# A delta-rule recurrence on VectorE: readouts in pairs over GpSimd's half-sums, small scalings moved to VectorE

## The chip, the cores and the metric

One core of a Trainium2 chip runs one program, a decoder layer with 32 sequences of 100 tokens and 128 channels. The metric is the device time of one execution in microseconds; the median of the runs counts.

## What is computed

The layer has three parts: a recurrent attention, a cross-attention over 1444 context rows for each sequence (16 heads of 8), and a mixture of 8 experts, with layer norms between. The change is in the first. For each sequence and each of 16 heads it keeps a state of 8 x 8 and goes over the tokens in order:

```python
def step(state, rkv):
    r_t, k_t, v_t = rkv
    pred = jnp.einsum('bhij,bhj->bhi', state, k_t)
    err = pred - v_t
    state = dec * state - et * (err[..., :, None] * k_t[..., None, :])
    n = jnp.maximum(jnp.sqrt(jnp.sum(state * state, axis=(-2, -1), keepdims=True)), 1e-08)
    state = state * jnp.where(n > max_norm, max_norm / n, 1.0)
    wkv = jnp.einsum('bhij,bhj->bhi', state, r_t)
    return (state, wkv)
```

k and v are normalised to length 1 before it; `wkv` is normalised over time and head, projected and gated behind it.

## The kernel before

**Layout.** Sequence and head group lie on the 128 partitions (32 sequences x 4 groups of 4 heads), so a state is 4 x 8 x 8 = 256 elements of each partition, and r, k, v of a token are 32 elements each in the tile `rkv`. The clipping of the norm can't set in for these decays; a test at the start takes the branch without it. In that branch the decay is folded into the operands: k is divided by a power of the decay (`pwi`), r is multiplied by one (`pw`), and the state needs no scaling in a step.

**A step** (`step`, L1238 to L1252) is five instructions of VectorE: the product of the state with the next k (L1241, `dk` and state both in SBUF), the outer product of `err` and k into `upd` in PSUM (L1243), the correction of the next `err` for this step (L1244), the new state (L1247), and the reduction that makes the next `err` (L1250). The ring `prod` has, beside the 8 products for each output, one column for -v and one for the correction, so that one reduction sums all. States alternate between two buffers. Every wait counts one semaphore, `recur`, in units of `STEPS` instructions a step.

**The readout** is shared. GpSimd multiplies the new state with r (L1050, 256 elements, into the one tile `rprod`) when the product of the following step is through; VectorE sums it at the end of the same step (`read_out`, L1229 to L1233, 256 elements to 32).

**GpSimd's small work** (L1028 to L1058) stands between these products: `scale_r` multiplies r of four tokens with the powers, `minus_v` writes -v of four tokens into the ring (L1038), each every fourth step; L1250 waits for it with `minus_v_set`.

**Preparation on VectorE.** Tokens fall into three spans (16, 32, 52 tokens). For each, `turn` (L1098) transposes the projected r, k, v as ScalarE brings them from PSUM, `sum_squares` (L1104) and `norm` (L1110 to L1129) scale k and v to length 1 and with the root of eta, and `kk_of` makes the products of neighbouring k. Span 0 is ready before the loop, span 1 is normed behind step 1, span 2 behind step 30; the turns of span 2 are hung into the steps by the table `TURN_AT`.

**What runs beside it.** TensorE goes through an order that `plan()` writes out by hand: for each of 32 sequences six groups that project keys and values of the context (`project_kv`, L513), with the late units of r, k, v and the gate between (`project`, L534). ScalarE empties them from PSUM in the same order (`follow`, L861), including the squares and roots of the spans, and SyncE's queue stores keys and values to HBM. Behind the last one TensorE posts two small matmuls (L561, L563), for which VectorE waits with `gnb_posted` before L1291; then come the group norm (L1297), the output projection (L569) and the cross-attention (L611, L625).

Of the kernel before, what the change touches and what calls it, by code (L numbers as in the profile page):

```python
# [52 lines left out]
STEPS = 6  # L53
# [21 lines left out]
ORDER = (*range(KEEP, B), *range(KEEP))  # L75

# [25 lines left out]
SUMS2_AT, NORM2_AT, KK2_AT = 23, 30, 32  # L102

# [36 lines left out]
def build(nc, xT, xT_b, ctxT, Wrkvg, mix, WoT, vec_c, bias_t, dec_in, eta_in,  # L140
          Wq, Wk, Wv, Wxo, gate_wT, gate_b, dec_all_in, headsel_in, mask_in, w1, w2, w3, b12, b3, ident_in, iota_in, out):
    with ExitStack() as ctx:
# [112 lines left out]
        nrm = view(carve(T * 8), T * 8)  # L255
# [60 lines left out]
        rprod_ready = sem("rprod_ready")  # L316
        r_scaled = sem("r_scaled")
# [81 lines left out]
        std3 = sem("std3")  # L399

# [616 lines left out]
        def _(pool):  # L1017
# [7 lines left out]
            with pool.If(may_clip):  # L1025
                pool.sem_inc(rprod_ready, T)
            with pool.Else():
                def scale_r(m):  # L1028
                    pool.wait_ge(turned, UNITS.index((0, 4 * m // CW)) + 1)
                    r4 = rkv[:, 4 * m:4 * m + 4, 0:32].rearrange("p t (h d) -> p t h d", d=D)  # L1030
                    nc.gpsimd.tensor_tensor(r4, r4, pw[:, 4 * m + 1:4 * m + 5, :].unsqueeze(3).broadcast_to(
                        [128, 4, Q4, D]), ALU.mult).then_inc(r_scaled, 1)

                def minus_v(m):
                    pool.wait_ge(normed, 1 + sum(4 * m + 4 >= hi for _, hi in ROWS[:-1]))
                    if m >= 2:
                        pool.wait_ge(recur, STEPS * (4 * m - 4))
                    nc.gpsimd.tensor_scalar(prods[:, 4 * (m % 2):4 * (m % 2) + 4, :, D],  # L1038
                                            rkv[:, 4 * m + 1:4 * m + 5, 64:96], -1.0, None, ALU.mult
                                            ).then_inc(minus_v_set, 1)  # L1040

                pool.wait_ge(normed, 1)
                minus_v(0)
                scale_r(0)
                minus_v(1)
                for t in range(1, T + 1):
                    pool.wait_ge(recur, STEPS * t + 2 - (t == T))
                    if t % 4 == 1:
                        pool.wait_ge(r_scaled, t // 4 + 1)
                    nc.gpsimd.tensor_tensor(  # L1050
                        rprod.rearrange("p (h i j) -> p h i j", h=4, i=D),
                        state[t % 2].rearrange("p (h i j) -> p h i j", h=4, i=D),
                        rkv[:, t - 1, 0:32].rearrange("p (h d) -> p h d", d=D).unsqueeze(2).broadcast_to(
                            [128, 4, D, D]), ALU.mult).then_inc(rprod_ready, 1)
                    if t % 4 == 0 and 8 <= t + 4 < T:
                        minus_v(t // 4 + 1)
                    if t % 4 == 2 and t + 2 < T:
                        scale_r((t + 2) // 4)  # L1058
# [18 lines left out]
        def _(dve):  # L1077
# [9 lines left out]
            link(V.memset(rkv[:, T:T + 1, :], 0.0))  # L1087
            link(V.memset(dk[:, T, :], 0.0))
# [21 lines left out]
            def norm(link, k):  # L1110
# [9 lines left out]
                link(V.tensor_tensor(nv2, nv2, root_eta[:].unsqueeze(1).broadcast_to([128, 2 * n, Q4]), ALU.mult))  # L1120
# [7 lines left out]
                kv = rkv[:, lo:hi, 32:96].rearrange("p t (h d) -> p t h d", d=D)  # L1128
                V.tensor_tensor(kv, kv, nv8.unsqueeze(3).broadcast_to([128, n, 8, D]), ALU.mult).then_inc(normed, 1)  # L1129
# [39 lines left out]

            def vec_of(tile, t, o):  # L1170
                return tile[:, bass.ds(t, 1), o:o + 32].rearrange("p o (h d) -> p (o h) d", d=D)
# [16 lines left out]
            with dve.If(may_clip):  # L1188
                link, n = chained(dve, chain, n_pre)
                for k in range(NSP):  # L1190
# [5 lines left out]
                    norm(link, k)  # L1196
                assert n[0] == NSP * n_span
                dve.sem_inc(chain, NSP)
# [24 lines left out]
            with dve.Else():  # L1223
# [14 lines left out]
                def step(t):  # L1238
                    u, p, base = t % 2, prod[t % RING], STEPS * t + 2 - (t > 0)
                    dve.wait_ge(recur, base - 1 - (t > 1))  # L1240
                    V.tensor_tensor(p[:, :, :, 0:D], st4[u], over_i(at(dk, t + 1, 0)), ALU.mult).then_inc(recur, 1)  # L1241
                    dve.wait_ge(recur, base - (t > 1))
# [3 lines left out]
                    dve.wait_ge(recur, base + 2)  # L1246
                    V.tensor_tensor(state[1 - u][:, :], state[u][:, :], upd, ALU.subtract).then_inc(recur, 1)  # L1247
# [3 lines left out]
                    if t:  # L1251
                        read_out(t)  # L1252
# [12 lines left out]
                norm(link, 0)  # L1265
# [4 lines left out]
                V.tensor_scalar(err, at(rkv, 0, 64), -1.0, None, ALU.mult).then_inc(recur, 1)  # L1270
                for t in range(T):
                    step(t)
                    if t == 1:
                        norm(link, 1)
                        kk_of(1)
                    for i in TURN_AT.get(t, ()):
# [3 lines left out]
                    if t == NORM2_AT:  # L1280
                        norm(link, 2)
# [3 lines left out]
                assert n[0] == NSP * (n_span + 1)  # L1285
                dve.wait_ge(recur, T * STEPS + 2)

            n_pre += NSP * (n_span + 1)
# [378 lines left out]
```

## Time and profile before

| what | us |
|---|---|
| median of 3 runs | 1175.53 (1174.74 to 1176.18) |
| the profiled execution, its time | 1174.53 |
| its span, first to last instruction | 1172.7 |
| recurrence, VectorE's first L1241 to its last readout | 33.17 to 252.43 |
| cross-attention, TensorE | about 302 to 978 |
| experts, TensorE | about 978 to 1172 |

The span is what the views of the trace divide; the execution's own time is 1.8 us longer. Start times are counted from the span's start. The start of an instruction on VectorE can lie a little before the end of the one ahead of it. A bracket in a timeline says how long the engine sat idle before the instruction, and whose end let it go on.

### The profile page before, as it was taken

To read this page: it belongs to the slowest core of one execution; us is meant where nothing else is said; L and a number is where in the kernel's file an instruction comes from. 1 tells how busy PE (TensorE), PEld (TensorE's weight loads), DVE (VectorE), ACT (ScalarE), POOL (GpSimd) and SP (SyncE) were. 2 spreads that over 40 slices of the span, in tenths; PEclk is the share of its full clock that TensorE was granted. 3 is DMA by queue.
4 is the path that set the end of the run, shared out by engine and by line. 5 is a ranking of instruction groups with operands and counts; after the bars stand their busy time and mean duration, and the time that the engine had idled before them with its cause. 6 is when DMAs were issued, how large, how long until landed. Compare 5 with 4: busy or idle time off the path is not lost.

```text
span 1172.7 us, 30415 instructions
## 1 busy us (share of the span) xinstructions
PE 1100.8 (94%) x11415; PEld 559.1 (48%) x11415; DVE 581.3 (50%) x1839; ACT 892.3 (76%) x1369; POOL 110.2 (9%) x165
## 2 busy tenths in 40 slices
PE   7879999936999999999999999999999995999997
PEld 3457666623334444444444434444444442677775
DVE  7999999997231131321312213122131122788886
ACT  4567656746888998989989989898998993655654
POOL 2243455522000000000000000000000000000000
PEclk9899999978899999999999999999999997999999
DMA  4488999950221221312212113122131200000000
GB/s 158 167 282 323 412 410 410 348 216 1 68 100 57 81 86 55 111 55 81 86 55 99 67 64 102 55 84 82 55 111 55 81 30 2 1 15 7 7 15 15
DMA packets 32317, 132.22 MB, mean 113 GB/s; under 512 B 4384, under 2 KB 11532, under 8 KB 32140
## 3 DMA queue, kind: packets, MB, share of 16 engines
q1 hardware_dynamic: 32268, 131.62, 31.3%
q8 instruction: 24, 0.39, 0.1%
q14 instruction: 25, 0.20, 0.0%
HBM read 78.00 MB, written 53.61 MB: 112 GB/s over the span
## 4 chain that ended last, share of the span: by engine, by line
PE 73%; DVE 22%; issue 3%; ACT 1%; DMA 0%; POOL 0%; DVEq 0%; SPq 0%; ACTq 0%; POOLq 0%
PE ps L611 30%; PE ps L625 26%; PE ps L764 5%; DVE ps L1250 4%; PE ps L752 4%; PE ps L757 4%; DVE ps L1243 3%; DVE arena L1241 3%; DVE arena L1231 3%; PE ps L607 1%; DVE arena L1244 1%; DVE arena L1101 1%; PE ps L745 1%; DVE arena L1129 1%; DVE arena L1247 1%
## 5 line engine op out<-in xcount | busy, mean ns | idle before, releaser
L953 ACT ACTIVATE arena<-ps 128x400 f32<-128x400 f32 (+4 forms) x864 | 610.1, 762 | 66.5 <-PE ps L611 37.4
L611 PE MATMUL ps<-arena 32*128 32x400 f32 (+1 forms) x3072 | 383.6, 544 | 0.9 <-issue 0.7
L625 PE MATMUL ps<-arena 128*18 128x200 f32 x6144 | 337.0, 336 | 3.2 <-issue 2.9
L625 PEld LDWEIGHTS ps<-arena 128*18 128x18 f32 x6144 | 142.3, 97 | 265.3 <-issue 118.6
L1381 DVE COPY arena<-ps 128x400 f32<-128x400 f32 x32 | 18.4, 574 | 379.3 <-PE ps L625 379.3
L611 PEld LDWEIGHTS ps<-arena 32*128 32x128 f32 (+1 forms) x3072 | 126.7, 177 | 131.7 <-ACT arena L953 103.9
L525 PEld LDWEIGHTS ps<-wv_s,arena 128*128 128x128 f32 (+1 forms) x768 | 89.6, 189 | 23.0 <-DMA arena<-ctxT_dram 10.5
L525 PE MATMUL ps<-wv_s,arena 128*128 128x128 f32 (+1 forms) x768 | 98.0, 281 | 2.0 <-DMA arena<-ctxT_dram 1.5
L530 PE MATMUL ps<-arena,wk_s 128*128 128x482 f32 (+1 forms) x192 | 85.1, 578 | 0.0
L1050 POOL TENSOR_TENSOR arena<-arena 128x256 f32<-128x256 f32 x100 | 72.7, 727 | 129.4 <-DVE arena L1241 128.6
L1583 DVE SCALAR_TENSOR_TENSOR arena<-ps,arena 100x128 f32<-100x128 f32 x256 | 71.7, 343 | 22.9 <-PE ps L764 20.8
L764 PEld LDWEIGHTS ps<-arena 128*100 128x100 f32 x512 | 62.6, 167 | 17.8 <-issue 9.5
L1397 DVE TENSOR_TENSOR xo<-ps,x_all 100x128 f32 (+1 forms) x32 | 9.3, 292 | 121.7 <-PE ps L607 121.7
L988 ACT ACTIVATE arena<-ps,arena 128x400 f32<-128x400 f32 x64 | 37.7, 589 | 40.4 <-PE ps L752 39.3
L764 PE MATMUL ps<-arena 128*100 128x128 f32 x512 | 65.5, 273 | 0.0
L757 PE MATMUL ps<-arena 128*128 128x400 f32 x128 | 55.5, 515 | 0.1
L752 PE MATMUL ps<-arena 128*128 128x400 f32 x128 | 55.1, 524 | 0.0
L851 ACT ACTIVATE arena<-ps 128x512 f32<-128x512 f32 (+1 forms) x66 | 34.8, 563 | 25.4 <-PE ps L525 12.9
L1374 DVE TENSOR_REDUCE kabs<-arena 128x1 f32<-128x1444 f32 x32 | 52.7, 1647 | 0.0
L994 ACT ACTIVATE arena<-ps,arena 128x400 f32<-128x400 f32 x64 | 37.8, 591 | 18.6 <-PE ps L757 16.0
L530 PEld LDWEIGHTS ps<-arena,wk_s 128*128 128x128 f32 x192 | 34.4, 189 | 35.6 <-issue 30.8
L858 ACT ACTIVATE arena<-ps,vecc 128x482 f32<-128x482 f32 (+1 forms) x66 | 43.3, 661 | 10.5 <-PE ps L530 4.1
(165 smaller groups left out, 910.2 us busy)
## 6 DMA issues: line engine op xcount, KB each, us to landing
arena<-v_d SPq DMA_DIRECT2D x30, 864.0 KB, 4.4
arena<-ctxT_dram SPq DMA_DIRECT2D x32, 722.0 KB, 8.3
arena<-k_d SPq DMA_DIRECT2D x30, 722.0 KB, 4.1
v_d<-arena SPq DMA_DIRECT2D x22, 864.0 KB, 9.9
k_d<-arena SPq DMA_DIRECT2D x22, 722.0 KB, 10.9
v_d<-x_all SPq DMA_DIRECT2D x10, 864.0 KB, 10.9
k_d<-x_all SPq DMA_DIRECT2D x10, 722.0 KB, 11.9
arena<-xT_b_dram SPq DMA_DIRECT2D x1, 1600.0 KB, 9.4
```

What stands on the lines that cost most here:

```text
L525: last = nc.tensor.matmul(ps[0:m, i, t % 4 * C:(t % 4 + 1) * C], ctx_s[u][:, t * 128:t * 128 + m], wv_s[:], start=True, stop=True)
L530: nc.tensor.matmul(ps[:, 3 + i, 0:KC[i]], wk_s[:], ctx_s[u][:, o:o + KC[i]], start=True, stop=True).then_inc(kv_posted, 1)
L611: return nc.tensor.matmul(ps[0:m, bank, 0:4 * T], kT[u][lo:lo + 32, t * 128:t * 128 + m], qbd[u][lo:lo + 32, :, :], start=True, stop=True)
L625: last = nc.tensor.matmul(ps[32 * j:32 * j + 2 * VW, ACC, un * 200:un * 200 + 200], vst[u][0:m, t, c:c + 2 * VW], pexp[t % 3][0:m, o:o + 200],
L752: nc.tensor.matmul(ps[:, 2 + e % 2, 0:GT], wexp[0][:, e, :], x2T[u][:, :], start=True, stop=True).then_inc(h1_posted, 1)
L757: nc.tensor.matmul(ps[:, 4 + e % 2, 0:GT], wexp[1][:, e, :], h1[e % 2][:, :], start=True, stop=True).then_inc(h2_posted, 1)
L764: last = nc.tensor.matmul(ps[0:T, 6 + e % 2, b * C:(b + 1) * C], h2[e % 2][:, b * T:(b + 1) * T], wexp[2][:, e, :], start=True, stop=True)
L953: nc.scalar.activation(pexp[t % 3][0:m, 4 * T * lo:4 * T * hi].rearrange("p (a n) -> p a n", a=hi - lo), ps[0:m, bank:bank + hi - lo, 0:4 ...
L1050: nc.gpsimd.tensor_tensor(rprod.rearrange("p (h i j) -> p h i j", h=4, i=D), state[t % 2].rearrange("p (h i j) -> p h i j", h=4, i=D), rkv ...
L1250: V.tensor_reduce(err, p[:, :, :, :], AX.X, ALU.add).then_inc(recur, 1)
L1374: V.tensor_reduce(kabs[:, u:u + 1], kT[u][:, :], AX.X, ALU.max, apply_absolute_value=True).then_inc(chain, 1)
L1583: last = V.scalar_tensor_tensor(x2[u][:, b, :], ps[0:T, 6 + e % 2, b * C:(b + 1) * C], cw[u][:, b, e:e + 1], x2[u][:, b, :], ALU.mult, ALU ...
```

## The change

- A readout takes two steps at once, in every second step: VectorE sums 2 x 128 elements to 64. For it GpSimd adds, behind each product, its two halves (4 and 4 of 8) into a ring of four slots (`half`), and its products alternate between two tiles.
- `scale_r` and `minus_v` move from GpSimd to VectorE: r is scaled by spans (ahead of the loop, behind step 8, behind step 44), -v is made between the product L1241 and L1243 of every fourth step.
- `norm` scales k only; the factor for v gets the sign, and v is scaled where -v is made.
- `STEPS` is 5; the readout has a semaphore of its own. L1247 waits for GpSimd's product of the step before.

```diff
-STEPS = 6
+STEPS = 5
+HALVES = 4
+R_AT = (None, 8, 44)
...
+        free = S + KT * H * VW
+        half = x1_all[:, free:free + HALVES * 128].rearrange("p (r n j) -> p r n j", r=HALVES, j=D // 2)
+        rprods = [rprod, x1_all[:, free + HALVES * 128:free + HALVES * 128 + 256]]
...
                 for t in range(1, T + 1):
-                    pool.wait_ge(recur, STEPS * t + 2 - (t == T))
-                    if t % 4 == 1:
-                        pool.wait_ge(r_scaled, t // 4 + 1)
+                    pool.wait_ge(recur, STEPS * t + (3 if t < T else 1))
+                    pool.wait_ge(r_scaled, span_of(t - 1) + 1)
+                    if t > 2:
+                        pool.wait_ge(half_ready, t - 2)
                     nc.gpsimd.tensor_tensor(
-                        rprod.rearrange("p (h i j) -> p h i j", h=4, i=D),
+                        rprods[t % 2].rearrange("p (h i j) -> p h i j", h=4, i=D),
...
-                    if t % 4 == 0 and 8 <= t + 4 < T:
-                        minus_v(t // 4 + 1)
-                    if t % 4 == 2 and t + 2 < T:
-                        scale_r((t + 2) // 4)
+                    pool.wait_ge(rprod_ready, t)
+                    if t > HALVES:
+                        pool.wait_ge(read_done, (t - HALVES + 1) // 2)
+                    rp = rprods[t % 2].rearrange("p (n j) -> p n j", j=D)
+                    nc.gpsimd.tensor_tensor(half[:, (t - 1) % HALVES, :, :], rp[:, :, 0:D // 2], rp[:, :, D // 2:D],
+                                            ALU.add).then_inc(half_ready, 1)
...
+            link(V.memset(nrm[:, 8 * T:8 * T + 8], 0.0))
...
-                link(V.tensor_tensor(nv2, nv2, root_eta[:].unsqueeze(1).broadcast_to([128, 2 * n, Q4]), ALU.mult))
...
+                    link(V.tensor_tensor(nv8[:, :, 0:Q4], nv8[:, :, 0:Q4], eta4, ALU.mult))
+                    link(V.scalar_tensor_tensor(nv8[:, :, Q4:], nv8[:, :, Q4:], -1.0, eta4, ALU.mult, ALU.mult))
...
-                kv = rkv[:, lo:hi, 32:96].rearrange("p t (h d) -> p t h d", d=D)
-                V.tensor_tensor(kv, kv, nv8.unsqueeze(3).broadcast_to([128, n, 8, D]), ALU.mult).then_inc(normed, 1)
+                m = 8 if general else Q4
+                kv = rkv[:, lo:hi, 32:32 + D * m].rearrange("p t (h d) -> p t h d", d=D)
+                V.tensor_tensor(kv, kv, nv8[:, :, 0:m].unsqueeze(3).broadcast_to([128, n, m, D]), ALU.mult).then_inc(normed, 1)
...
                 def read_out(t):
-                    dve.wait_ge(rprod_ready, t)
-                    V.tensor_reduce(wkv[:, t, :].rearrange("p (h d) -> p h d", d=D),
-                                    rprod.rearrange("p (h i j) -> p h i j", h=4, i=D), AX.X, ALU.add
-                                    ).then_inc(recur, 1)
+                    dve.wait_ge(half_ready, t)
+                    r = (t - 2) % HALVES
+                    V.tensor_reduce(wkv[:, t - 1:t + 1, :], half[:, r:r + 2, :, :], AX.X, ALU.add).then_inc(read_done, 1)
+                def scale_r(k):
+                    lo, hi = ROWS[k]
+                    dve.wait_ge(turned, FIRST[k] + 3 * (SPANS[k][1] - SPANS[k][0]))
+                    r4 = rkv[:, lo:hi, 0:32].rearrange("p t (h d) -> p t h d", d=D)
+                    V.tensor_tensor(r4, r4, pw[:, lo + 1:hi + 1, :].unsqueeze(3).broadcast_to([128, hi - lo, Q4, D]),
+                                    ALU.mult).then_inc(r_scaled, 1)
+                def minus_v(m):
+                    dve.wait_ge(normed, span_of(min(4 * m + 4, T - 1)) + 1)
+                    V.tensor_tensor(prods[:, 4 * (m % 2):4 * (m % 2) + 4, :, D].rearrange("p t (h d) -> p t h d", d=D),
+                                    rkv[:, 4 * m + 1:4 * m + 5, 64:96].rearrange("p t (h d) -> p t h d", d=D),
+                                    scale_v(4 * m + 1, 4 * m + 5), ALU.mult).then_inc(minus_v_set, 1)
...
                     V.tensor_tensor(p[:, :, :, 0:D], st4[u], over_i(at(dk, t + 1, 0)), ALU.mult).then_inc(recur, 1)
-                    dve.wait_ge(recur, base - (t > 1))
+                    dve.wait_ge(recur, base)
+                    if t % 4 == 0 and t + 4 < T:
+                        minus_v(t // 4 + 1)
...
                     dve.wait_ge(recur, base + 2)
+                    if t > 1:
+                        dve.wait_ge(rprod_ready, t - 1)
                     V.tensor_tensor(state[1 - u][:, :], state[u][:, :], upd, ALU.subtract).then_inc(recur, 1)
...
-                    if t:
-                        read_out(t)
+                    if t > 1 and t % 2:
+                        read_out(t - 1)
...
                 sum_squares(1)
+                scale_r(0)
+                minus_v(0)
```

## Rows read from the trace of the kernel before

**Rows 1.** The page's chain that ended last: share of the span by engine
```profile
PE 73%; DVE 22%; issue 3%; ACT 1%; DMA 0%; POOL 0%; DVEq 0%; SPq 0%; ACTq 0%; POOLq 0%
```

**Rows 2.** Stretches: us, busy time and count of each engine, TensorE clock, DMA share, GB/s
```profile
33.08:252.43 219.35, 201.57 (x1006) 133.41 (x1006) 217.81 (x633) 140.60 (x254) 95.72 (x147) 0.96 0.89 340
...
75.00:90.00 15.00, 9.12 (x39) 6.21 (x38) 15.00 (x50) 7.41 (x11) 7.22 (x12) 0.77 0.72 274
```

**Rows 3.** Timeline of VectorE, a step without and one with readout: start us, us
```profile
33.17 0.42 DVE L1241 TENSOR_TENSOR arena<-arena 128x256 f32<-128x256 f32 x1
...
34.70 0.42 DVE L1241 TENSOR_TENSOR arena<-arena 128x256 f32<-128x256 f32 x1
...
119.17 0.42 DVE L1241 TENSOR_TENSOR arena<-arena 128x256 f32<-128x256 f32 x1
...
120.69 0.41 DVE L1231 TENSOR_REDUCE arena<-arena 128x32 f32<-128x256 f32 x1
...
121.02 0.42 DVE L1241 TENSOR_TENSOR arena<-arena 128x256 f32<-128x256 f32 x1
```

**Rows 4.** VectorE's groups by shape up to 310 us: busy us, mean ns, idle before
```profile
L1129 DVE TENSOR_TENSOR arena<-arena 128x3328 f32<-128x3328 f32 x1 | 3.6, 3625 | 0.0
...
L1129 DVE TENSOR_TENSOR arena<-arena 128x2048 f32<-128x2048 f32 x1 | 2.3, 2291 | 0.0
...
L1125 DVE TENSOR_TENSOR arena<-arena 128x1664 f32<-128x1664 f32 x1 | 1.9, 1893 | 0.0
...
L1125 DVE TENSOR_TENSOR arena<-arena 128x1024 f32<-128x1024 f32 x1 | 1.2, 1224 | 0.0
...
L1125 DVE TENSOR_TENSOR arena<-arena 128x512 f32<-128x512 f32 x1 | 0.7, 691 | 0.0
...
L1122 DVE TENSOR_TENSOR arena<-arena 128x208 f32<-128x208 f32 x1 | 0.4, 374 | 0.0
...
L1122 DVE TENSOR_TENSOR arena<-arena 128x128 f32<-128x128 f32 x1 | 0.3, 291 | 0.0
```

**Rows 5.** Timeline of VectorE in the last norm
```profile
109.47 2.75 DVE L1116 RECIPROCAL arena<-arena 128x416 f32<-128x416 f32 x1
...
112.25 0.59 DVE L1120 TENSOR_TENSOR arena<-arena,root_eta 128x416 f32<-128x416 f32 x1
```

**Rows 6.** Timeline of VectorE ahead of the recurrence
```profile
30.87 2.29 DVE L1107 TENSOR_REDUCE arena<-xo 128x256 f32<-128x2048 f32 x1 [2.13 <-ACT xo L817]
```

**Rows 7.** Timeline of VectorE at the end of the recurrence
```profile
249.24 0.41 DVE L1241 TENSOR_TENSOR arena<-arena 128x256 f32<-128x256 f32 x1
...
252.01 0.42 DVE L1231 TENSOR_REDUCE arena<-arena 128x32 f32<-128x256 f32 x1 [0.84 <-POOL arena L1050]
...
252.68 0.16 DVE L1291 TENSOR_TENSOR bo<-ps,vecc 128x1 f32<-128x1 f32 x1 [0.25 <-DVE arena L1231]
```

**Rows 8.** Timeline of GpSimd in the recurrence
```profile
119.66 0.73 POOL L1050 TENSOR_TENSOR arena<-arena 128x256 f32<-128x256 f32 x1 [10.87 <-DVE arena L1241]
...
122.22 0.65 POOL L1038 TENSOR_SCALAR arena<-arena 128x128 f32<-128x128 f32 x1
...
129.82 0.40 POOL L1031 TENSOR_TENSOR arena<-arena 128x128 f32<-128x128 f32 x1
```

**Rows 9.** Timeline of GpSimd and VectorE at the kernel's start
```profile
3.68 1.54 POOL L1020 MEMSET x_all<- 128x1728 f32 x1
...
3.73 1.52 DVE L1092 TENSOR_SCALAR mixc_s<-mix_s 128x4 f32<-128x4 f32 x1 [1.43 <-DMA mix_s<-mix_dram]
...
8.98 0.17 DVE L1158 TENSOR_SCALAR arena<-dec_eff 128x4 f32<-128x4 f32 x1
```

**Rows 10.** Timeline of TensorE at the end of the projection
```profile
244.70 0.44 PE L563 MATMUL ps<-wxo_s,xo 128*100 128x128 f32 x2
```

**Rows 11.** Timeline of VectorE and ScalarE, the turn of step 18
```profile
81.13 0.30 DVE L1101 STREAM_TRANSPOSE arena<-arena 128x128 f32<-128x128 f32 x1
...
81.47 2.98 ACT L817 ACTIVATE xo<-arena 128x3328 f32<-128x3328 f32 x1 [7.19 <-DVE arena L1101]
```

More of the change, by code:

```diff
@@ L75, with span_of @@
 ORDER = (*range(KEEP, B), *range(KEEP))
+def span_of(t):
+    return next(k for k, (_, hi) in enumerate(ROWS) if t < hi)
 def plan():
@@ L316, in build @@
         rprod_ready = sem("rprod_ready")
+        half_ready = sem("half_ready")
+        read_done = sem("read_done")
         r_scaled = sem("r_scaled")
@@ L1108, in sum_squares, with norm @@
                                 AX.X, ALU.add).then_inc(norm2_ready, 1)
-            def norm(link, k):
+            def norm(link, k, general):
                 lo, hi = ROWS[k]
@@ L1119, in norm @@
                 dve.wait_ge(sig_done, 3)
-                link(V.tensor_tensor(nv2, nv2, root_eta[:].unsqueeze(1).broadcast_to([128, 2 * n, Q4]), ALU.mult))
+                if general:
+                    link(V.tensor_tensor(nv2, nv2, root_eta[:].unsqueeze(1).broadcast_to([128, 2 * n, Q4]), ALU.mult))
+                else:
+                    eta4 = root_eta[:].unsqueeze(1).broadcast_to([128, n, Q4])
+                    link(V.tensor_tensor(nv8[:, :, 0:Q4], nv8[:, :, 0:Q4], eta4, ALU.mult))
+                    link(V.scalar_tensor_tensor(nv8[:, :, Q4:], nv8[:, :, Q4:], -1.0, eta4, ALU.mult, ALU.mult))
                 f = fk[:, 0:Q4 * n].rearrange("p (t h) -> p t h", h=Q4)
@@ L1195, in _ @@
                     sum_squares(k)
-                    norm(link, k)
+                    norm(link, k, True)
                 assert n[0] == NSP * n_span
-                dve.sem_inc(chain, NSP)
+                dve.sem_inc(chain, NSP * (1 + n_more))
                 dve.wait_ge(normed, NSP)
@@ L1264, in _ @@
                 turns(3, 5)
-                norm(link, 0)
+                norm(link, 0, False)
                 turns(5, 9)
@@ L1268, in _ @@
                 sum_squares(1)
+                scale_r(0)
+                minus_v(0)
                 dve.sem_inc(recur, 1)
-                V.tensor_scalar(err, at(rkv, 0, 64), -1.0, None, ALU.mult).then_inc(recur, 1)
+                V.tensor_tensor(err, at(rkv, 0, 64), scale_v(0, 1).rearrange("p o h d -> p (o h) d"), ALU.mult).then_inc(recur, 1)
                 for t in range(T):
@@ L1273, in _ @@
                     if t == 1:
-                        norm(link, 1)
+                        norm(link, 1, False)
                         kk_of(1)
+                    if t == R_AT[1]:
+                        scale_r(1)
+                    if t == R_AT[2]:
+                        scale_r(2)
                     for i in TURN_AT.get(t, ()):
@@ L1280, in _ @@
                     if t == NORM2_AT:
-                        norm(link, 2)
+                        norm(link, 2, False)
                     if t == KK2_AT:
```

34 lines of the change are left out of this document (11 added, 23 removed).

## The prediction

> **What bounds the kernel now.** I read the page first. The chain that ended last runs 73% on TensorE and 22% on VectorE [rows 1], so VectorE matters in one stretch only: the recurrence. The table of stretches shows it. Between 33.08 and 252.43 us VectorE is busy 217.81 of 219.35 us [rows 2]; TensorE beside it projects keys and values (201.57 us busy, DMA share 0.89). After it stand the group norm, the output projection and the attention, which wait for the last value read out. What is taken off VectorE here comes off the end, until the projection beside it ends last.
>
> The timeline of VectorE gives the price of a step. A step with its readout takes 119.17 to 121.02 = 1.85 us, and the readout L1231 holds the engine 0.33 us of it, though it is 0.41 us long: the next instruction starts about 0.08 us before its end [rows 3]. Step 0, which has no readout, takes 33.17 to 34.70 = 1.53 us [rows 3]. So a readout in the chain is worth 0.32 to 0.33 us; I take 0.325. The other five instructions stay as they are: the product still stands between the reduction that makes `err` and its first reader, so no dependency comes closer, and step 0 has shown that without a stall.
>
> **Part by part, on VectorE.** *Readouts.* Between the first product of step 0 and that of step 99 there are 98 readouts now; in pairs there are 48 (behind steps 3, 5, ... 97). One pair reads 2 x 128 elements, as many as one readout now. It writes 64 instead of 32; by the slope of the reductions' and products' rows that is between 0 and 0.03 us each, and I take 0, since the rows go by elements read. 50 x 0.325 = -16.25 us (upper end -14.7).
>
> *Negated v.* 24 instructions of 128 elements go into the loop. The product of 128 elements takes 0.29 us [rows 4], less the overlap of 0.08: 24 x 0.21 = +5.0 us. It stands between product and L1243, on the path.
>
> *Scaling of r.* Two large instructions in the loop, 1024 and 1664 elements: 1.22 and 1.89 us [rows 4], less the overlap: +2.95 us.
>
> *Norms 1 and 2.* Their last product covers k alone: 2048 to 1024 elements saves 1.07 us, 3328 to 1664 saves 1.73 [rows 4]. In exchange one instruction (0.59 us for 416 elements [rows 5]) becomes two of 0.37 [rows 4], each with a gap of 0.03 to 0.04: +0.2 each. Together -2.4 us.
>
> *Ahead of the loop.* Norm 0 gives 1.22 - 0.69 - 0.2 = 0.3 us back, and because ScalarE's square, for which VectorE sits idle 2.13 us [rows 6], starts behind it, the sum of squares moves up with it. But the scaling of r (512 elements, 0.61) and the first negated v (0.21) now follow that sum, where GpSimd did both in the idle time: net +0.5 us. The new memset lies under the wait for the first DMA: 0.
>
> *Added waits.* 98 times L1247 also waits for GpSimd's product of the step before, which ended about a microsecond earlier: nothing is late. What a second, satisfied wait costs behind one that binds, L1120 shows: it waits for L1116 and for `sig_done`, and starts 0.03 us after L1116's end [rows 5]. So 0, with 98 x 0.03 = 3 us as the upper end.
>
> *The tail.* GpSimd's last product no longer waits for the last readout, but two more of its instructions stand in the row. From the product of step 99: GpSimd starts at 0.49, product 0.73, half-sum 0.41, product 0.73, half-sum 0.41, two gaps of 0.07, and the readout from 2.9 to 3.35. Now it ends at 252.43 - 249.24 = 3.19 [rows 7]. +0.15 us.
>
> Sum: -16.25 + 5.0 + 2.95 - 2.4 + 0.5 + 0.15 = -10.05 us.
>
> **GpSimd.** It loses 25 + 25 small instructions and gains 100 half-sums of 128 elements. No row has this one: the nearest by operation and size is L1031 with 0.40 us; L1038 of 128 elements, another operation, took 0.65 [rows 8]. I take 0.41 and keep 0.65 as the end. With the product's start 0.07 us behind VectorE's product (119.66 against 119.59) [rows 3, 8] and the same gap before the half-sum, GpSimd is done 1.70 us into its step, within the 1.53 + something of the next: it isn't the bound by its own work.
>
> But that end overlaps the next product L1241. In the steps without readout it starts at 1.53, while the half-sum runs from 1.29 to 1.70. Now nothing of the kind occurs: L1038 ends at 122.22 + 0.65 = 122.87, just where a step begun at 121.02 ends [rows 3, 8]. Both engines' instructions there read two operands from SBUF. The trace has one case of an overlap that costs: L1092 on 4 elements took 1.52 us while GpSimd's memset L1020 ran, and ended 0.03 us behind it, against 0.17 for L1158 on 4 elements [rows 9]. So a held instruction behaves as if started 0.14 us before GpSimd's end. For L1241 that is 1.70 - 0.14 - 1.525 = 0.035 us in 25 steps, and in the 25 even steps that carry a negated v nothing (product at 1.735): +0.9 us. Bounds: 0, if the two don't meet in this form at all, and 6.8 us, if L1241 is held to GpSimd's end (rival 1).
> The Trainium skill speaks against this change: "SBUF — State Buffer", section "Who interferes with whom", says that a VectorE instruction with two SBUF inputs and a GpSimd one that reads SBUF exclude each other for the whole instruction. By that rule the sum would be that of rival 1, not mine; no row here shows it for this pair of forms.
>
> **What is late next.** VectorE would arrive at L1291 at 252.68 - 10.05 + 0.9 = 243.5 us [rows 7]. L1291 waits for `gnb_posted`, and TensorE posts it with L563, behind the last projection, ending at 245.14 [rows 10]. This end moves too, but less. ScalarE sits idle 7.19 us until the turn of step 18 on VectorE (81.13) lets it square the last span [rows 11], and TensorE stands behind ScalarE. Up to there VectorE gains 10 readouts (-3.25), norm 1 (-0.9), and pays 5 negated v (+1.05), one scaling (+1.14), the start (+0.5): -1.5 us. From there the projection is bound by TensorE and DMA, so it ends 1.5 us earlier: 243.65, and L1291 can start at about 243.7. Everything behind (group norm and on) waits for that. Gain 252.68 - 243.7 = 9.0 us.
> The profiled execution took 1174.53 us around a span of 1172.7, and the median shown is 1175.53, 1.0 above. 1174.5 - 9.0 = 1165.5, that is 1166.5 against the median. A measurement of this kernel can tell about 0.2%, 2.35 us.
>
> **Rivals.**
> *1. The half-sum holds L1241 to its end.* 25 steps x (1.70 - 1.525) + 25 x (1.83 - 1.735, its product having waited for the negated v) = 4.4 + 2.4 = 6.8 us. Gain 10.05 - 6.8 = 3.3: 1172.2. For it: the L1092 row is a full hold. Against: that row's op ended too soon behind GpSimd for a hold to the very end. Chance 0.18.
> *2. Slower: the same hold, and a half-sum as long as L1038.* With 0.65 us it ends at 1.94: 25 x 0.415 + 25 x 0.335 + 50 x 0.09 (steps with readout are hit too) = 23 us, tail +0.5: 1175.5 - 10 + 23.7 = 1189. It loses from a half-sum of 0.48 us on (50 x length - 13.75 = 10.05). For it: strided inputs in runs of four. Against: L1031 and L1050 have two inputs as the half-sum has, and go by elements. Chance 0.09. With the milder hold of 0.14 us and 0.65 us it would be 25 x 0.275 + 25 x 0.195 = 11.75 + 0.5: about 1177.7, no change that can be told; chance 0.05.
> *3. The projection doesn't move up.* If DMA alone sets its end, L1291 starts at 245.2 and the gain is 7.5: 1168.0. For it: DMA share 0.89 over the stretch. Against: the share is lowered by the stall at 75 to 90 us (0.72, TensorE busy 9.12 of 15 us) [rows 2], which shortens. Chance 0.10. On the other side the projection may come up by more, as TensorE's granted clock, 0.77 on average around that stall [rows 2] in which it has no work, may fall for less time; then VectorE's own sum counts, 243.5: 1166.3, little else.
> That a pair reads wrong or the pairing isn't made I give nothing: the diff issues a readout in odd steps only.
>
> **How the numbers follow.** Forecast 0.58 (1166.5), rival 1 0.18, rival 2 0.09, its mild form 0.05, rival 3 0.10. The range reaches down past VectorE's whole 10.05 us, with a microsecond for TensorE's clock behind the loop, 1164.5, and up over rival 1 with some of the unpriced waits, 1173.5; rival 2 in both forms is left out. Faster: 0.58 + 0.18 + 0.10 less a little of rival 1 with added waits, 0.83; same 0.08; slower 0.09.
>
> **What would show it.** 50 readouts of 128x64 at about 0.41 us; 1.53 us from product to product in an even step, 1.85 in an odd one, 0.21 more with a negated v. If L1241 in the steps behind an even one is longer than 0.42 us, the port is the cause, and its length says how long it holds. The half-sum at 0.41 us. An idle time before L1291 with TensorE's L563 as releaser, L563 ending near 243.6. ScalarE's 7.19 us shortened to 5.7. Wrong if L1241 grows by over 0.15 us, if the half-sum passes 0.48, or if VectorE shows idle time inside the steps.

## The result: 1166.15 us, and the profile after

The changed kernel takes 1166.15 us (median of 6 runs, 1164.54 to 1167.49), the kernel before 1175.86 us in 6 runs on the same chip (1171.81 to 1178.50): ratio 0.9918, 95% interval [0.9905, 0.9930]. Faster by 0.8%, within the range, and 0.35 us from the forecast. The number is right; the way to it is only partly right, and the profile shows that.

The profiled execution took 1167.11 us around a span of 1165.3, against 1174.53 and 1172.7 before: 7.4 us less. The medians differ by more (9.7), because the profiled execution of before lies 1.3 us below the median of that comparison and that of after 1.0 us above its own.

The page's chain that ended last, by engine, and the stretch of the recurrence in the table of stretches (us, busy time and count of PE, PEld, DVE, ACT, POOL, granted TensorE clock, DMA share, GB/s), answering to [rows 1, 2]:

```profile
PE 74%; POOL 10%; issue 8%; DVE 6%; ACT 1%; POOLq 0%; DMA 0%; DVEq 0%; SPq 0%; ACTq 0%
```
```profile
33.50:246.74 213.24, 200.38 (x1006) 132.72 (x1006) 211.06 (x611) 140.38 (x253) 118.59 (x200) 0.98 0.89 339
75.00:90.00 15.00, 8.12 (x31) 5.74 (x29) 15.00 (x50) 7.54 (x11) 9.44 (x16) 0.77 0.67 261
```

The chain now names GpSimd for 10% and VectorE for 6%. That comes from how a chain is followed back (the new wait of L1274 leads over to GpSimd, though L1274 never sat idle for it): the stretch shows VectorE busy 211.06 of 213.24 us and GpSimd 118.59. VectorE is still the bound.

VectorE's groups between 33 and 247 us by shape (busy us, mean ns, idle before), and GpSimd's:

```profile
L1268 DVE TENSOR_TENSOR ps<-ps,arena 128x256 f32<-128x256 f32 x100 | 44.0, 440 | 0.0
L1264 DVE TENSOR_TENSOR arena<-arena 128x256 f32<-128x256 f32 x100 | 43.1, 431 | 0.1
L1243 DVE TENSOR_REDUCE arena<-x_all 128x64 f32<-128x256 f32 x50 | 20.5, 409 | 1.1 <-POOL x_all L1058 1.1
L1254 DVE TENSOR_TENSOR arena<-arena 128x128 f32<-128x128 f32 x25 | 9.6, 382 | 0.0
L1249 DVE TENSOR_TENSOR arena<-arena 128x1664 f32<-128x1664 f32 x1 | 1.9, 1882 | 0.0
L1127 DVE SCALAR_TENSOR_TENSOR arena<-arena,root_eta 128x208 f32<-128x208 f32 x1 | 0.4, 374 | 0.0
```
```profile
L1058 POOL TENSOR_TENSOR x_all<-x_all 128x128 f32<-128x128 f32 x50 | 22.9, 458 | 3.9
```

Fifty readouts (L1243) of 0.409 us, as forecast: 64 outputs cost no more than 32. The scaling of r (L1249, 1.88) and the split norm (0.374) are as costed. Two are not: the negated v (L1254) takes 0.382 us where 0.29 was taken from [rows 4], and the half-sum (L1058) 0.458 where 0.41 was taken from [rows 8]. And the product (L1264) is 0.431 on average, where it was 0.413 before.

The timeline of both engines, from the end of an even step into an odd one (the fourth line is the product of the odd step):

```profile
125.94 0.73 POOL L1049 TENSOR_TENSOR arena<-arena 128x256 f32<-128x256 f32 x1 [0.59 <-DVE arena L1264]
126.58 0.49 DVE L1277 TENSOR_REDUCE ps<-arena 128x32 f32<-128x320 f32 x1
126.75 0.46 POOL L1058 TENSOR_TENSOR x_all<-arena 128x128 f32<-128x128 f32 x1
126.97 0.52 DVE L1264 TENSOR_TENSOR arena<-arena 128x256 f32<-128x256 f32 x1
127.41 0.42 DVE L1268 TENSOR_TENSOR ps<-ps,arena 128x256 f32<-128x256 f32 x1
```

The half-sum runs to 127.21; the product, sent at 126.97, takes 0.52 instead of 0.42. 127.21 - 0.14 = 127.07, and 127.07 + 0.42 = 127.49, where it does end. The hold is there, and it lasts until 0.14 us before the end of GpSimd's instruction, the same 0.14 us that the prediction took from [rows 9], from another pair of instructions. Eighteen of the 50 odd steps show it; the others follow a negated v or another interruption and find GpSimd done.

The end of the recurrence on VectorE, and TensorE's last small matmul, answering to [rows 7, 10]:

```profile
243.22 0.51 DVE L1264 TENSOR_TENSOR arena<-arena 128x256 f32<-128x256 f32 x1
...
246.32 0.42 DVE L1243 TENSOR_REDUCE arena<-x_all 128x64 f32<-128x256 f32 x1 [1.07 <-POOL x_all L1058]
246.99 0.16 DVE L1324 TENSOR_TENSOR bo<-ps,vecc 128x1 f32<-128x1 f32 x1 [0.25 <-DVE arena L1243]
```
```profile
244.28 0.44 PE L578 MATMUL ps<-wxo_s,xo 128*100 128x128 f32 x2
```

L1324 is L1291 of before. It starts at 246.99 instead of 252.68: **5.69 us earlier, not 9.0**. TensorE is done at 244.72 and isn't what it waits for.

The rest of the gain lies far behind. After the attention VectorE jumps past a branch that isn't taken, and sits idle until the first instruction of the experts' norm. The timeline of VectorE after, and the same place in a second profile of the unchanged kernel before (its first had 3.88):

```profile
982.20 0.87 DVE L1528 BATCH_NORM_STATS2 arena<-xo 100x6 f32<-100x128 f32 x4 [1.57 <-issue]
```
```profile
990.61 0.87 DVE L1495 BATCH_NORM_STATS2 arena<-xo 100x6 f32<-100x128 f32 x4 [3.97 <-issue]
```

3.88 to 1.57 us: 2.31 us on the critical path, with no work of the change near it. 5.69 + 2.31 = 8.0; 0.6 us is given back behind, and 7.4 us are left in the profiled executions. (From the experts' norm to the end it is 183.1 us here, 182.5 before and 181.8 when the changed kernel was profiled again: this part scatters by itself.)

### The profile page after: what moved, and what is told of

Read it like the earlier page. It is cut to its first block, busy times and chain, and to the rows that moved or that the text cites. A ratio compares the mean times of both kernels' runs of the same rounds, so it can differ in the third digit from the quotient of the medians.

```text
span 1165.3 us, 30716 instructions
## 1 busy us (share of the span) xinstructions
PE 1100.4 (94%) x11415; PEld 558.4 (48%) x11415; DVE 575.0 (49%) x1821; ACT 893.0 (77%) x1369; POOL 131.5 (11%) x215
## 4 chain that ended last, share of the span: by engine, by line
PE 74%; POOL 10%; issue 8%; DVE 6%; ACT 1%; POOLq 0%; DMA 0%; DVEq 0%; SPq 0%; ACTq 0%
PE ps L626 30%; PE ps L640 27%; PE ps L779 5%; PE ps L767 4%; PE ps L772 4%; POOL x_all L1058 4%; POOL arena L1049 3%; POOL x_all L1049 3%; PE ps L622 1%; PE ps L760 1%; PE ps L745 1%; DVE arena L1103 0%; DVE arena L1363 0%; PE ps L556 0%; POOLq L1048 0%
## 5 line engine op out<-in xcount | busy, mean ns | idle before, releaser
L1277 DVE TENSOR_REDUCE ps<-arena 128x32 f32<-128x320 f32 x100 | 48.8, 488 | 0.5
```

Of the source, the lines that this page charges most:

```text
L1277: V.tensor_reduce(err, p[:, :, :, :], AX.X, ALU.add).then_inc(recur, 1)
```

## The experiments

All ratios are against the kernel before on the same chip. "Start of the norm" is the start of L1291 or L1324, wherever it lies in the kernel.

**The changed kernel again.**

> The changed kernel once more, unaltered. Two things are open: how much of the 9.7 us between the medians is the recurrence (its trace gives 5.7 us up to the instruction behind the last readout), and whether the stretch in which VectorE waits for nothing visible between its last flag test and the statistics of the experts' part (2.80 us before, 0.49 us after) belongs to the program or to the single execution. Theory A (it goes with the program's code): 0.4 to 0.6 us again, time near 1166. Theory B (it varies from execution to execution): another value between 0.4 and 3 us.

1166.66 us, ratio 0.9936 [0.9919, 0.9953]. Start of the norm 246.84, idle time behind the jump 1.58 (the expectation leaves out the first 1.08 us of it: its 0.49 and 2.80 are 1.57 and 3.88 here): the short gap belongs to this program, it is no accident of an execution.

**No half-sums.** GpSimd signals only; the sums are those of a constant, so the readouts are not computed.

```diff
-                    nc.gpsimd.tensor_tensor(half[:, (t - 1) % HALVES, :, :], rp[:, :, 0:D // 2], rp[:, :, D // 2:D],
-                                            ALU.add).then_inc(half_ready, 1)
+                    pool.sem_inc(half_ready, 1)
```

> GpSimd's 100 half-sums are left out; VectorE sums a tile that is set once, so the readouts' values are not computed, but VectorE's instructions are the same. Theory A (the product in the steps without readout is held by the half-sum, 0.10 us in 25 steps, and the tail waits for two half-sums): the product of every step takes 0.42 us, the recurrence is 2.6 us shorter, the tail about 1.0 us shorter, 3.6 us in all: 1162.5. Rival (the product is longer there for another reason, such as following the reduction directly): the 0.52 us stay, only the tail shortens: 1165.

1167.14 us, ratio 0.9947 [0.9930, 0.9964]. Its group of products, and VectorE's timeline behind the loop:

```profile
L1265 DVE TENSOR_TENSOR arena<-arena 128x256 f32<-128x256 f32 x100 | 41.3, 413 | 0.1
```
```profile
245.34 0.16 DVE L1325 TENSOR_TENSOR bo<-ps,vecc 128x1 f32<-128x1 f32 x1 [1.89 <-PE ps L579]
```

Without half-sums the products are 0.413 on average, as before the change: 100 x 0.018 = 1.8 us of hold. The whole loop is 2.6 us shorter (206.95 instead of 209.59); the rest is four steps (46, 62, 78, 94) that are 0.2 us longer in the changed kernel, with 0.12 us of idle time ahead of the reduction, and not here. Now the projection sets the start of the norm (idle time 1.89, TensorE named). The total isn't shorter, because this kernel has the long gap behind the jump, 3.93 us; with the short one it would be about 1164.8. So the loop did what theory A says, and the total missed it by these 2.35 us and by the wait for the projection.

**A memset behind each half-sum.**

```diff
+                    nc.gpsimd.memset(scratch[:, 0:150], 0.0)
```

> Behind each half-sum GpSimd also sets 150 elements of a scratch area, about 0.22 us, an instruction that writes SBUF and reads none. Theory A (only GpSimd's reads hold the product, as both read through one port): the product of the steps without readout stays at 0.52 us, time within 1 us of the changed kernel: 1166. Rival (any GpSimd instruction holds it, as the memset at the start seemed to do to a small instruction): the hold grows by about 0.2 us in the even steps, those with the negated v included: products of 0.6 to 0.75 us, 50 x 0.15 to 0.2: 1174 to 1177.

1166.73 us, ratio 0.9929 [0.9914, 0.9944]. Both engines' timeline:

```profile
127.03 0.45 POOL L1059 TENSOR_TENSOR x_all<-arena 128x128 f32<-128x128 f32 x1
127.25 0.51 DVE L1266 TENSOR_TENSOR arena<-arena 128x256 f32<-128x256 f32 x1
127.42 0.22 POOL L1061 MEMSET x_all<- 128x150 f32 x1
127.69 0.42 DVE L1270 TENSOR_TENSOR ps<-ps,arena 128x256 f32<-128x256 f32 x1
```

The memset ends at 127.64; held by it, the product would end at 127.92. It ends at 127.76, as without it, and the memset isn't prolonged either. So it isn't GpSimd's being busy that holds the product. It also says that [rows 9], where a memset ran beside a one-operand instruction, was no evidence for this pair: a memset doesn't hold the two-operand product at all. Why L1092 took 1.52 us there stays open.

**A small addition behind each half-sum** (64 pairs, with a semaphore that VectorE doesn't wait for).

```diff
+                    if t < T - 1:
+                        pool.wait_ge(extra, t - 1)
+                        nc.gpsimd.tensor_tensor(scratch[:, 0:64].rearrange("p (n j) -> p n j", j=D // 2), rp[:, 0:16, 0:D // 2],
+                                                rp[:, 0:16, D // 2:D], ALU.add).then_inc(extra, 1)
```

> Behind each half-sum GpSimd also adds 64 pairs of elements into a scratch area, about 0.3 us with its gap, an instruction that reads two operands. It ends about 0.35 us after the half-sum. Theory A (hold until 0.14 us before the end of GpSimd's last reading instruction): products of 0.85 to 0.9 us in the 25 even steps without negated v, 0.6 in those with it, 0.5 in the odd ones: +9 +5 +4 = about 16 to 20 us, 1184. Rival (the two don't interact): no change, 1166.

1172.02 us, ratio 0.9977 [0.9967, 0.9988]; start of the norm 252.50. Neither number: 5.5 us instead of 17 or 0. The timeline says why:

```profile
207.49 0.46 POOL L1061 TENSOR_TENSOR x_all<-arena 128x128 f32<-128x128 f32 x1
...
207.91 0.32 POOL L1065 TENSOR_TENSOR x_all<-arena 128x64 f32<-128x64 f32 x1
207.99 0.52 DVE L1271 TENSOR_TENSOR arena<-arena 128x256 f32<-128x256 f32 x1
```

The addition ends at 208.23; less 0.14 is 208.09, and 208.09 + 0.42 = 208.51, the product's end. The rule for the end of a hold stands. What was wrong in the expectation is that the addition would hold every product that it meets. In the odd steps in which the half-sum itself still runs when the product comes, the product goes next and the addition waits (0.50 instead of 0.32 us):

```profile
203.91 0.46 POOL L1061 TENSOR_TENSOR x_all<-arena 128x128 f32<-128x128 f32 x1
204.13 0.51 DVE L1271 TENSOR_TENSOR arena<-arena 128x256 f32<-128x256 f32 x1
204.32 0.50 POOL L1065 TENSOR_TENSOR x_all<-arena 128x64 f32<-128x64 f32 x1
```

In most other steps the addition ends only 0.18 to 0.25 us into the product. So more products are hit by little (mean 0.483) instead of half of them by much.

**The negated v without gaps.** It goes into a scratch; the column that is summed with `err` is set to 0 once, so the negated v doesn't enter the result.

```diff
-                    V.tensor_tensor(prods[:, 4 * (m % 2):4 * (m % 2) + 4, :, D].rearrange("p t (h d) -> p t h d", d=D),
+                    V.tensor_tensor(scratch[:, 0:128].rearrange("p (t h d) -> p t h d", t=4, d=D),
```

> The changed kernel, with the negated v written without gaps into a scratch of its own (the column that err is summed with is set to 0 once, so the outputs miss the negated v). Theory A: the instruction takes 0.38 us instead of 0.29 because it writes every tenth element; then it falls to 0.29 here, a step that carries it from 1.81 to about 1.74, and the loop by 24 x 0.07 to 0.09 = 1.7 to 2.2 us: 1164.7. Rival B: the price is the operand that is repeated over the eight elements, or the four-dimensional form: 0.38 and 1.81 stay, 1166.7.

1164.90 us, ratio 0.9911 [0.9895, 0.9927]. Its group:

```profile
L1258 DVE TENSOR_TENSOR x_all<-arena 128x128 f32<-128x128 f32 x25 | 7.1, 283 | 0.0
```

0.283 instead of 0.382, the step that carries it 1.73 instead of 1.81, the loop 2.06 us shorter (207.53). The instruction behind it is back at 0.42. A alone fits: inputs, shape and place in the step are the same. The output's tile differs beside its stride, but L1122 in [rows 4] writes 128 elements into that tile in 0.29. VectorE pays 0.1 us for writing 128 single elements ten apart.

**Single readouts, and only the moved work.** The kernel before, with `scale_r`, `minus_v` and the split norm on VectorE.

```diff
+                    if t % 4 == 0 and t + 4 < T:
+                        minus_v(t // 4 + 1)
...
+                    if t == R_AT[1]:
+                        scale_r(1)
+                    if t == R_AT[2]:
+                        scale_r(2)
```

> The kernel before with single readouts, and of the change only what was moved to VectorE (negated v, scaling of r, the norms in their new form). Theory A: the prices add up as in the changed kernel, so that step carries 24 x 0.28 = 6.7, plus 2.95 for the scalings, less 2.4 for the norms, plus 0.5 ahead of the loop: VectorE reaches the norm behind the loop 7.8 us later, 1183 us if the gap behind the jump is as long as before, 1180.5 if it is as short as in the changed kernel. No product of a step is longer than 0.42 us, since GpSimd has only its product left. Rival B: the negated v costs 0.28 only beside half-sums, and 0.21 here: 6.1 us later, 1181.3.

1181.06 us, ratio 1.0045 [1.0032, 1.0058]. Start of the norm 260.37: 7.69 us later than before, where 7.8 was expected, and a gap of 1.58 behind the jump. Its negated v, with no half-sum in the kernel:

```profile
L1237 DVE TENSOR_TENSOR arena<-arena 128x128 f32<-128x128 f32 x25 | 9.5, 380 | 0.0
```

The step that carries it is 2.13 instead of 1.85. So 0.28 is its price by itself (B falls), and the moved half of the change makes the kernel slower.

**Pairs, and nothing moved.** The changed kernel with `scale_r`, `minus_v` and the norm as they were: both small instructions stand on GpSimd behind a half-sum. The code is that of before, with one number changed for the new `STEPS`:

```diff
+                        pool.wait_ge(recur, STEPS * (4 * m - 4) + 2)
...
+                    if t % 4 == 0 and 8 <= t + 4 < T:
+                        minus_v(t // 4 + 1)
+                    if t % 4 == 2 and t + 2 < T:
+                        scale_r((t + 2) // 4)
```

> The changed kernel with the negated v and the scaling of r left on GpSimd, behind the half-sum of every other step each. Theory A: each product on VectorE acts as if started 0.14 us before the end of GpSimd's last instruction of the row before. With 0.65 us behind the half-sum (end 2.44 us into the step) that is 0.78 us in 24 steps, with 0.40 us (2.19) 0.53 us in 24 others, 31 us together against 16.25 that the pairs bring: 15 us slower than before, 1190. Rival B: as with the 64 additions behind the half-sum, the row on GpSimd shifts and part of the hold goes; by what was seen there, 5.5 us of a forecast 17, it would be a third, 10 us, and the kernel about 1169.

**1162.42 us, ratio 0.9889 [0.9874, 0.9905]**: better than both kernels, and both theories were wrong. Both engines' timeline where the negated v (L1053) stands behind a half-sum (L1077):

```profile
206.24 0.46 POOL L1077 TENSOR_TENSOR x_all<-arena 128x128 f32<-128x128 f32 x1
206.46 0.52 DVE L1267 TENSOR_TENSOR arena<-arena 128x256 f32<-128x256 f32 x1
206.66 0.83 POOL L1053 TENSOR_SCALAR arena<-arena 128x128 f32<-128x128 f32 x1
206.90 0.42 DVE L1269 TENSOR_TENSOR ps<-ps,arena 128x256 f32<-128x256 f32 x1
```
```profile
L1053 POOL TENSOR_SCALAR arena<-arena 128x128 f32<-128x128 f32 x25 | 21.6, 865 | 20.1 <-DVE arena L1153 20.1
L1046 POOL TENSOR_TENSOR arena<-arena 128x128 f32<-128x128 f32 x25 | 14.2, 569 | 0.0
```

The product L1267 waits for the half-sum (0.52 instead of 0.42) and then goes ahead of L1053, though that stands directly behind the half-sum on GpSimd. L1053 is the one that waits: the product ends at 206.98, and 206.98 - 0.14 + 0.65 = 207.49, its end. It takes 0.865 us on average against 0.65 [rows 8], L1046 0.569 against 0.40. The delay falls on GpSimd. L1269, which reads one operand from PSUM, isn't held beside it at all. The Trainium skill has this: "SBUF — State Buffer", section "Who interferes with whom", says that the order of issue, not the shape, decides which of the two waits. The trace agrees (VectorE's product came 0.20 us before L1053); the expectation had left that out.

The work left on GpSimd isn't quite free for VectorE. The late end of L1053 pushes GpSimd's next product and half-sum back, and that half-sum holds the following product by 0.07 us (0.49 instead of 0.42; behind L1046 there is none):

```profile
208.16 0.46 POOL L1077 TENSOR_TENSOR x_all<-x_all 128x128 f32<-128x128 f32 x1
208.41 0.49 DVE L1267 TENSOR_TENSOR arena<-arena 128x256 f32<-128x256 f32 x1
```

In 24 steps that is some 1.7 us. All holds of this kernel come to 5.1 us (100 products of 0.464 instead of 0.413 us), and they close the sum: 16.25 - 5.1 = 11.15, and the loop is 11.18 us shorter than before. None of its steps has the idle time ahead of the reduction that four steps of the changed kernel have, though it has half-sums too; so half-sums alone don't make that idle time.

The loop lasts 204.89 us, 4.70 less than in the changed kernel, and VectorE then waits for the projection:

```profile
241.15 0.42 DVE L1259 TENSOR_REDUCE arena<-x_all 128x64 f32<-128x256 f32 x1 [1.07 <-POOL x_all L1077]
...
243.44 0.16 DVE L1319 TENSOR_TENSOR bo<-ps,vecc 128x1 f32<-128x1 f32 x1 [1.87 <-PE ps L578]
```

**The same again**, on another chip.

> The pairs with the negated v and the scaling of r left on GpSimd, once more. Theory A: the two engines take turns instruction by instruction: the product on VectorE waits for the half-sum alone and goes ahead of what stands behind it on GpSimd, which is then itself held (0.83 instead of 0.65 us, 0.58 instead of 0.40). So the work left there costs VectorE nothing, VectorE is done with the loop at 241.6 us, and the norm behind it waits for the projection (243.0 to 245): 1162.4 to 1164. Rival B: the first timing of it was a lucky one, and it is like the changed kernel, 1166.5.

1163.70 us, ratio 0.9899 [0.9878, 0.9920]; start of the norm 243.57. The profile repeats, and theory A holds except for its "nothing", which is 1.7 us. The intervals of the two kernels still touch (upper ends 0.9905 and 0.9920 here, lower ends 0.9905 and 0.9919 in the changed kernel); the two medians of each (1162.4 and 1163.7 against 1166.2 and 1166.7) and the profiles speak for 2.5 to 4 us.

**The last two steps read out directly.**

```diff
-                read_out(T)
+                for t in (T - 1, T):
+                    dve.wait_ge(rprod_ready, t)
+                    V.tensor_reduce(wkv[:, t, :].rearrange("p (h d) -> p h d", d=D),
+                                    rprods[t % 2].rearrange("p (h i j) -> p h i j", h=4, i=D), AX.X, ALU.add
+                                    ).then_inc(read_done, 1)
```

> The changed kernel, with the last two steps read out by VectorE from their products as before, without half-sums. Theory A: the chain behind the last product of VectorE loses the half-sum of step 100 and its gap and the one of step 99, and gains one readout of 0.33: the norm behind the loop starts 0.7 to 1.1 us earlier (bo2 at 245.9 to 246.3), 1165.8. The projection, which ends at 244.7 to 245.0, is then still ahead of it. Rival B: the projection already sets this place: nothing, 1166.7.

Start of the norm 246.03 instead of 246.99, as A says, but 1168.40 us, ratio 0.9936 [0.9923, 0.9950]: no gain in the total. From the start of the norm to the beginning of the gap behind the jump it takes 735.6 us, against 733.6 in the changed kernel. The stretch from 20 to 40 us behind the start of the norm (same columns as above), first the changed kernel, then this one:

```profile
266.99:286.99 20.00, 14.56 (x74) 8.31 (x74) 16.77 (x83) 17.97 (x48) 6.21 (x6) 1.00 0.00 1
```
```profile
266.03:286.03 20.00, 15.09 (x70) 9.08 (x70) 15.38 (x74) 16.56 (x44) 6.20 (x6) 0.91 0.00 1
```

The granted clock is 0.91 there instead of 1.00: 20 x 0.09 = 1.8 us of full speed, some 2 us given back. The pairs alone show the same one stretch later (changed kernel, then the pairs):

```profile
286.99:306.99 20.00, 17.69 (x152) 7.14 (x152) 6.71 (x12) 16.08 (x26) 0.00 (x0) 0.83 0.31 80
```
```profile
283.44:303.44 20.00, 17.35 (x143) 7.18 (x145) 7.03 (x13) 14.80 (x26) 0.00 (x0) 0.74 0.31 80
```

0.74 instead of 0.83, and 735.8 instead of 733.6 us. In the kernel with the flat v it is 0.91, and 732.0. The kernel before with 48 memsets (below) has 0.91 and 732.7, against 0.83 and 733.7 without them, though its norm starts at the same 252.66: an earlier start isn't needed for it. So what a kernel wins before this place comes out up to 2 us smaller or larger behind it. That the lower clock costs these 2 us is read from the sizes; no run changed the clock alone.

**The gap behind the jump.** The kernel before unchanged, and with 16 or 48 tiny memsets on VectorE in its idle time of 14.64 us ahead of its last flag test:

```diff
+            for q in range(16):
+                dve.wait_ge(extra, q)
+                V.memset(clip_test[:, 3, 0:1], 0.0).then_inc(extra, 1)
+            dve.wait_ge(extra, 16)
```

> The kernel before, unchanged. Theory A: the idle time behind VectorE's jump past the unused branch belongs to the program's code: 3.88 us again, as in its first profile. Rival B: it varies from one execution to another, and comes out as 1.6 us here as well as 3.9.

> The kernel before, with 16 tiny memsets on VectorE where it sits idle for 14.64 us ahead of its last flag test. They change no work that anything waits for, only the place of what follows in VectorE's code. Theory A: the length of the idle time behind the jump (3.88 us here, 1.6 in the changed kernel) goes by where the code lies; with 16 more instructions it may be 1.6 us, and then the kernel is 2.3 us faster (ratio 0.998) without any change of its work. Rival B: it goes by something the change did (what the scheduler of the code or the data does there): 3.88 us stays with any padding, ratio 1.000.

> As with 16, with 48 tiny memsets, some 5 us in the same idle time of 14.64 us. Theory A: 1.6 or 3.9 us, and not the same for 0, 16 and 48 of them unless the place happens to fall alike; the time follows by 2.3 us. Rival B: 3.88 us in all three, ratio 1.000.

1174.68 us unchanged (ratio 0.9991 [0.9978, 1.0004]), 1176.11 with 16 (1.0002 [0.9991, 1.0014]), 1174.45 with 48 (0.9985 [0.9972, 0.9999]). The gap with 16 and with 48:

```profile
990.15 0.87 DVE L1500 BATCH_NORM_STATS2 arena<-xo 100x6 f32<-100x128 f32 x4 [3.81 <-issue]
```
```profile
989.48 0.88 DVE L1500 BATCH_NORM_STATS2 arena<-xo 100x6 f32<-100x128 f32 x4 [4.09 <-issue]
```

The length of the code just ahead of the jump doesn't decide it: theory A as I put it falls. In 14 profiles the gap is either 1.57 to 1.58 (nine, of seven different programs) or 3.8 to 4.1 us (the kernel before four times, with and without memsets, and the one without half-sums), and within 0.1 us the same in each repetition. The kernel before with only the moved work has the short one, so pairing isn't what shortens it. **What decides between the two stays open.**

## Why the prediction was right or wrong

**The time** was forecast at 1166.5 and is 1166.15, by a sum whose terms don't all hold. At the start of the norm 9.0 us were forecast and 5.69 came. 2.3 us from the gap behind the jump, which the prediction doesn't mention, and about 2 us by which the profiled executions lie off their medians, less 0.6 given back at the end, filled the difference. That the number fits to 0.35 us is luck; a right number doesn't prove its steps.

**Readouts**: right. Fifty of 0.409 us; an even step is 1.53, an odd one 1.85. **Scaling of r**: right (step 8 carries 1.13 us more, step 44 1.80; 2.95 forecast). **Norms**: right (0.87 and 1.54 us less, by comparing the steps 1 and 30 of the changed kernel with those of the pairs alone, whose step 30 also has 0.07 us of hold; 2.4 forecast). **Ahead of the loop**: right (first product at 33.63 instead of 33.17, +0.46; 0.5 forecast). **Added waits**: 0, right: undisturbed steps are 1.53 and 1.85 us long with them.

**Negated v**: the term was mis-sized. "The product of 128 elements takes 0.29 us" took a row that writes without gaps; this one writes every tenth element and takes 0.382, and the instruction behind it (L1268) 0.49 instead of 0.43. 0.28 a time instead of 0.21, 24 x 0.07 = 1.7 us. Written without gaps it costs 0.20 a step, as forecast.

**The hold**: that the half-sum would hold the product, and where, was right. The 0.14 us was right too, but by luck as far as is known: it came from a memset, and a memset doesn't hold the product. The half-sum's duration was read from the wrong neighbour. The half-sum takes 0.458, not 0.41, and its gap 0.08, not 0.07, so L1264 is held 0.10 us and not 0.035: 1.8 us, where 0.9 was forecast. Four steps that are 0.2 us longer, with idle time ahead of the reduction, where the kernel before has one such, make another 0.6. The prediction named idle time inside the steps as a sign of being wrong, and had no term for it. It is in every variant of the changed kernel that keeps its half-sums, and not in the pairs alone; its cause stays open. 1.7 + 0.9 + 0.6 = 3.2 of the 3.3 us that the loop is longer than forecast (6.48 gained, 9.8 forecast).

**Rival 1**, the hold to the end of the half-sum, is out: the product ends 0.14 us earlier than a hold to the half-sum's end would have it, in each row shown. By that section of the Trainium skill the two exclude each other for the whole instruction; the trace agrees that they exclude each other, but the hold ends 0.14 us before the reported end of the first, and the measurement decides. Perhaps the reading is over by then; no run shows why. **Rival 2** has the half-sum at 0.65; it is 0.458, just under the 0.48 named as the point from which it decides.

**The tail**: 3.52 us from the last product to the end of the readout; 3.34 forecast, 3.19 before. The two half-sums of 0.46 and the held last product make the rest.

**What is late next**: the wrong engine. The projection was to set the start of the norm, at 243.7. It ended at 244.72, only 0.42 us earlier than before, and VectorE came later still. Even the 0.42 can't be told from scatter: profiled again, the unchanged kernel before ended it at 247.13 instead of 245.14. ScalarE's square of the last span starts at 80.68, with VectorE's turn ahead of it as forecast, but 0.7 us later than forecast, and ScalarE's idle time ahead of it grew to 8.18 us, where 5.7 was forecast: it was done with its earlier work sooner. In kernels with the same work on TensorE and as much time on VectorE up to there, its last matmul ends between 243.6 (direct tail) and 246.0 us (memset), so its place moves by some microseconds by itself. In the kernels that free more of VectorE's time it does become the bound (idle times of 1.87 and 1.89 us before the norm), at 243.4 to 245.3.

**What the prediction never asked** is whether the moved work was worth moving. It costed -v and r on VectorE and their absence on GpSimd at zero, but not the third case, that they stay. That case is 2.5 to 4 us faster than the change. Of the change, pairing brings 9.1 us (243.57 against 252.68 at the start of the norm) before the projection stops it; moving takes 3.4 of them back. On VectorE's own path it takes more: the last product starts at 243.22 instead of 238.04, and the wait for the projection hides the rest.

## What to carry to other kernels

Cost each part of a change alone, and also the variant that leaves one part out: here the pairs gained what the moved scalings partly spent. Between VectorE and GpSimd, look at whose instruction comes first: work that stands behind GpSimd's running instruction costs VectorE little (here 0.07 us, through the half-sum that it delays), since a product of VectorE already waiting goes first. A duration borrowed from another row must match in the output's stride as well as in its size, and a total that fits must be checked at the first place where the chain was to be earlier.

## What the runs showed of the hardware that was not expected

- VectorE's product of 128 elements: 0.283 us written without gaps, 0.382 us written ten elements apart.
- A two-operand product on VectorE and a reading instruction on GpSimd go one after the other, whichever came first, until 0.14 us before the first one's reported end: shown with VectorE second (126.97, 207.99) and with GpSimd second (206.66). A memset of 0.22 us on GpSimd beside such a product, and a VectorE instruction with one operand in PSUM beside GpSimd's work, neither hold nor are held. The row of before in which a one-operand instruction of VectorE on 4 elements took 1.52 us beside GpSimd's memset [rows 9] isn't explained by this.
- A sum of the two halves of 8 on GpSimd, 128 elements out: 0.458 us, against 0.40 for the scaling of r with as many outputs.
- Behind a jump over a long unused branch VectorE needed 1.57 or 3.8 to 4.1 us, within 0.1 us the same each time for one program; 16 or 48 more instructions ahead of it didn't change it.
